# Projections moved from behind a unit's products to ahead of the last tile's single heads

## The diff under test

`product` takes a function, `within`, and calls it in the unit's last tile (`i == UT - 1`) after the four groups of three heads and ahead of the four single heads. For all sequences but the first, the projections of `planned[2 * j + 1]` are issued there, with the wait for `shift_ready` ahead of the one in unit 2. For the first sequence (b = 0) they stay behind the products. VectorE's, ScalarE's and GpSimd's programs are unchanged.

```diff
@@ -1204,10 +1204,13 @@
                         if step > 0:
                             last.then_inc(scores_done, 1)
 
-                def product(u, j):
+                def product(u, j, within):
+
                     for i in range(UT):
                         t = UT * j + i
                         for n in range(2 * GROUPS):
+                            if i == UT - 1 and n == GROUPS:
+                                within()
                             g = n % GROUPS
                             h, w, at = (HPG * g, 3 * S, 0) if n < GROUPS else (HPG * g + 3, S, 3 * S)
                             bank, first_col = score_place(i, g)
@@ -1332,17 +1335,26 @@
                                 pe.wait_ge(v_ready, 3 * (b - 1) + j + 1)
                         elif j == 0:
                             pe.wait_ge(first_sums.values_set, 4)
-                        product(u, j)
+                        later = planned[2 * j + 1]
+
+                        def within():
+                            if b > 0 and there(b + 1) and j == 2:
+                                pe.wait_ge(shift_ready, b + 2)
+                            for sequence, n in later if b > 0 else ():
+                                project(sequence, n)
+
+                        product(u, j, within)
                         if b == 0 and j == 0:
                             project_q(1)
                         if b == 0 and j == 2:
                             pe.wait_ge(bank_read, 4)
                             pe.wait_ge(terms_ready, 2)
                             sum_terms()
-                        if there(b + 1) and j == 2:
-                            pe.wait_ge(shift_ready, b + 2)
-                        for sequence, n in planned[2 * j + 1]:
-                            project(sequence, n)
+                        if b == 0:
+                            if j == 2:
+                                pe.wait_ge(shift_ready, 2)
+                            for sequence, n in later:
+                                project(sequence, n)
                         if b == B - 2 and j == NU - 1:
                             pe.wait_ge(bank_read, 6 * (B - 1))
                             pe.wait_ge(sel_ready, 1)
```

## The computation

```python
q = (Q @ Wq.T + bq).reshape(B, Sq, 16, 8).transpose(0, 2, 1, 3)   # B = 16, Sq = 56
k = (K @ Wk.T + bk).reshape(B, Sk, 16, 8).transpose(0, 2, 1, 3)   # Sk = 1500
v = (V @ Wv.T + bv).reshape(B, Sk, 16, 8).transpose(0, 2, 1, 3)
scores = jnp.einsum('bhqd,bhkd->bhqk', q, k) / jnp.sqrt(8) + mask
attn = jax.nn.softmax(scores, axis=-1)
out = jnp.einsum('bhqk,bhkd->bhqd', attn, v).transpose(0, 2, 1, 3).reshape(B, Sq, 128)
return out @ Wo.T + bo
```

## The kernel as it stood

| | before |
|---|---|
| time, median of 3 | 422.95 us |
| the profiled execution's own time | 422.49 us |
| its span | 420.9 us |
| TensorE matmul busy | 402.6 us (96%) |
| TensorE weight load busy | 314.3 us (75%) |
| ScalarE busy | 257.2 us (61%) |
| VectorE busy | 198.9 us (47%) |
| granted TensorE clock, mean | 0.993 |

### Profiler output for the unedited kernel

The page is one execution under the profiler, slowest core; times in us unless marked ns, Lnnn a source line. Parts: engine busy times, 40 slices in busy tenths (PEclk is TensorE's granted clock), DMA queues, the critical chain, the costliest instruction groups (busy, mean ns, idle before and its releaser), DMA issues.

```text
span 420.9 us, 17770 instructions
## 1 busy us (share of the span) xinstructions
PE 402.6 (96%) x8049; PEld 314.3 (75%) x8049; DVE 198.9 (47%) x496; ACT 257.2 (61%) x310; POOL 49.0 (12%) x62
## 2 busy tenths in 40 slices
PE   9988899999999999999999999999999999999992
PEld 5765577677677686686686686686879899999991
DVE  4587655445446446446446446444684421111114
ACT  5447656776776776776766766766685426444450
POOL 4401000000000000000000000404020024222003
PEclk9999999999999999999999999999999999999997
DMA  7600211220210210210211211013000031111001
GB/s 228 194 5 2 75 40 40 76 73 7 78 60 20 76 57 23 78 42 37 76 39 40 78 36 43 3 37 121 2 2 1 2 104 47 52 50 51 2 0 51
DMA packets 7102, 21.53 MB, mean 51 GB/s; under 512 B 1145, under 2 KB 3458, under 8 KB 7026
## 3 DMA queue, kind: packets, MB, share of 16 engines
q1 hardware_dynamic: 7026, 20.37, 14.9%
HBM read 19.91 MB, written 0.46 MB: 48 GB/s over the span
## 4 chain that ended last, share of the span: by engine, by line
PE 82%; issue 7%; DVE 5%; ACT 2%; POOL 1%; DMA 1%; POOLq 0%; ACTq 0%; DVEq 0%
PE ps L1199 20%; PE ps L1215 18%; PE ps L1053 10%; PE ps L1044 10%; PE ps L1990 8%; PE ps L1966 6%; PE ps L916 2%; ACT probs L1390 2%; PE ps L715 1%; PE ps L679 1%; DMA contexts_or_experts<-in_experts 1%; PE ps L724 1%; PE ps L659 1%; PE ps L706 1%; PE ps L1229 1%
## 5 line engine op out<-in xcount | busy, mean ns | idle before, releaser
L1390 ACT ACTIVATE probs<-ps,shift 125x896 f32<-125x896 f32 x192 | 179.5, 1006 | 79.4 <-PE ps L1199 79.4
L1199 PE MATMUL ps<-q_own,k_t 32*125 32x224 f32 x1536 | 93.1, 369 | 1.6 <-ACT probs L1390 1.6
L1199 PEld LDWEIGHTS ps<-q_own,k_t 32*125 32x125 f32 x1536 | 65.0, 181 | 38.5 <-ACT probs L1390 28.1
L1215 PEld LDWEIGHTS ps<-probs,values 125*32 125x32 f32 x3072 | 75.2, 110 | 19.0 <-issue 13.4
L1215 PE MATMUL ps<-probs,values 125*32 125x168 f32 (+1 forms) x3072 | 85.9, 260 | 0.2 <-ACT probs L1390 0.2
L2057 ACT ACTIVATE hid<-ps,b 128x512 f32<-128x512 f32 (+1 forms) x72 | 42.8, 637 | 46.5 <-PE ps L1966 46.5
L1990 PE MATMUL ps<-contexts_or_experts,hid 128*128 128x128 f32 x504 | 59.1, 275 | 1.0 <-DVE acc L2164 0.6
L1990 PEld LDWEIGHTS ps<-contexts_or_experts,hid 128*128 128x128 f32 x504 | 58.4, 192 | 1.9 <-ACT hid L2057 1.5
L1063 DVE COPY values<-ps 125x512 f32<-125x512 f32 x47 | 32.5, 692 | 45.9 <-PE ps L1053 45.1
L1053 PE MATMUL ps<-wts,contexts_or_experts 128*32 128x128 f32 (+1 forms) x1536 | 51.2, 274 | 0.5 <-DVE shift L1428 0.5
L1044 PE MATMUL ps<-contexts_or_experts,wts 128*32 128x500 f32 x384 | 49.1, 587 | 1.4 <-DVE q_t L1444 0.7
(11 more groups left out here) (161 smaller groups left out, 237.0 us busy)
## 6 DMA issues: line engine op xcount, KB each, us to landing
contexts_or_experts<-in_ctx_t SPq DMA_DIRECT2D x16, 750.0 KB, 4.3
contexts_or_experts<-in_experts SPq DMA_DIRECT2D x9, 512.0 KB, 3.5
x_and_y_cross<-in_mask SPq DMA_DIRECT2D x1, 656.2 KB, 10.7
const<-in_constants SPq DMA_DIRECT2D x1, 580.0 KB, 11.5
xt<-in_x_t SPq DMA_DIRECT2D x2, 224.0 KB, 2.8
xn<-in_x SPq DMA_DIRECT2D x1, 448.0 KB, 5.9
wts<-in_w_t SPq DMA_DIRECT2D x1, 384.0 KB, 4.8
out<-x_and_y_cross SPq DMA_DIRECT2D x1, 256.0 KB, 2.5
```

The source lines that it names most:

```text
L1199: last = nc.tensor.matmul(ps[0:KW, bank, at:at + GW], k_t[u][rows_, t * KW:(t + 1) * KW], q_own[u][rows_, :, :].rearrange("p h s -> p (h s ...
L1215: last = nc.tensor.matmul(ps[32 * g:32 * g + 32, OUT_BANK, at:at + w], values[u][0:KW, t, VC * h:VC * h + 32], probs[j % 2][0:KW, bank, fi ...
L1390: nc.scalar.activation(probs[j % 2][0:KW, 2 * pair:2 * pair + 2, :], ps[0:KW, 2 * pair:2 * pair + 2, 0:2 * GW], ACT.Exp, bias=shift[u][0:K ...
```

## On the chip

New time over old: 1.0167, so slower.

| | before | after |
|---|---|---|
| time, median | 423.06 us (6 runs) | 430.03 us (6 runs) |
| ratio | | 1.0167, 95% interval 1.0149 to 1.0185 |
| span of the profiled execution | 420.9 us | 427.8 us |
| granted TensorE clock, mean | 0.993 | 0.996 |
| one sequence in the steady stretch | 15.86 us | 16.42 us |

A forecast was written before the change was run, and what follows sets the result against it. TensorE was taken to bound the kernel where the change acts. 0.35 + 0.05 and half of 0.1 gave about 0.4 us a sequence, times 13, or 5.2 us: 428.0 us, from 423.4 to 431.0.

The forecast's parts named there:

- The chain by which the last unit pays: Last unit: product ends about 0.7 us later, delaying VectorE's split, the key copy and the next key projection.
- The size of that wait: At the next key projection: projection starts 0.20 us earlier, product ends about 0.7 us later, TensorE waits some 0.35 us.
- The sum: Per sequence: 0.35 + 0.05 over key projections and half of 0.1 give about 0.4 us; times 13, 5.2 us.
- No gain in the last unit itself: Last unit: projection's earlier end gives nothing back, as the scores behind it already wait for an exp.
- Unit 0 and unit 1: Unit 0: key projection can't start 0.20 us earlier, no gain, at worst 0.05 lost; unit 1's value projection alike, perhaps 0.1.
- Unit 2 neutral: Unit 2: the moved projection neither gains nor loses; no size given.
- The way to the other side: Single heads' loads hide under long key matmuls, 0.15 us at two projections a sequence, VectorE keeping up: 418.8 us; faster 0.12.

## Afterwards

### Why the direction and the cause were right, and which terms were too small

The change took the kernel from 423.06 to 430.03 us; 428.0 was predicted, with a range of 423.4 to 431.0. A sequence is worked in four units, 0 to 3; behind the last one VectorE splits the output bank in two steps and copies the key part that was projected last, which frees the one projection bank. The main cause of the 7 us is a wait of TensorE for the projection bank, which VectorE now empties too late, in the round behind each sequence's last unit (a round runs from one unit's scores to the next unit's): 0.45 us, in 13 sequences at most 5.9 us. It was shown three ways. With the last unit's projection alone put back behind its products the kernel took 424.49 us; with the last unit's projection alone moved it took 428.76; with the whole change kept and VectorE copying the keys ahead of splitting the output it took 424.23, while the same swap on the kernel before was worth nothing (423.09 against 422.99).

**The chain by which the last unit pays.** The prediction said that the product's end, once behind the projection, delays VectorE's split, the key copy behind it, and the next key projection. This held link by link. From the end of the product to the split were 0.18 us in both kernels (157.46 to 157.64, then 160.24 to 160.42, the end being that of the single heads' matmuls, 159.96 and 0.28), from the split to the key copy 0.82 (160.42 to 161.24), and from the copy's end to the next loads about 0.1 (161.97 to 162.08). The Trainium skill, "PSUM — Partial Sum Buffer", section "Engine vs sequencer instructions", says that VectorE's queue is strictly first in, first out. The trace after agrees: the key projection had ended at 160.14, and its copy started only at 161.24, behind the two steps of the split.

**The size of that wait: the step that was too small.** 0.35 us was forecast and 0.45 measured. The prediction let the product end 0.73 us later, taking the projection to be done 0.20 us sooner because eight weight loads were out of its way. Measured from the product's first load, its end went from 1.36 us (156.10 to 157.46) to 2.20 (158.04 to 160.24): 0.84 us. The loads did start earlier, 0.93 instead of 1.13 us behind the product's first, but the passes of three heads themselves run until 1.26, so the projection's matmuls moved up by 0.10 only: the eight passes of the single heads had cost TensorE 0.10 us, not the 0.20 of their loads. The slack at the next projection was about 0.39 us (the copy ended at 159.19, the handover takes 0.1, the loads came at 159.68), and 0.84 less 0.39 are the 0.45 measured. Over 13 sequences the missing 0.10 is 1.3 us of the 2.0 by which the forecast was low.

**The sum.** The other part of the miss is rounding. The terms 0.35, 0.05 and half of 0.1 make 0.45 us a sequence, which the prediction rounded down to 0.4 ahead of multiplying by 13; that is 0.65 us. (422.95 and 5.2 are 428.15 us, too, and not 428.0.) Unrounded, the terms would have given 428.8 us. With 0.56, as measured in the steady stretch, thirteen sequences give 430.3, a little over the 430.03 measured, as the first two lose less.

**No gain in the last unit itself.** The prediction gave nothing for the earlier end of the projection there, as the scores wait for an exp. The number held: that round took 3.48 us before and 3.49 after. The reason given was not what decided it. Sixteen of the scores' loads do wait for an exp, 0.18 us in both kernels (until 158.71, then 160.65), but the single heads now stand between the projection and the scores, and they give the 0.10 us back before the scores are reached. The chain shows it best with the bank's wait out of the way, in the kernel with the change and VectorE copying the keys first (start us, us, what; first the product before the change, ahead of the projection's 0.84 us at 157.46):

```profile
156.17 1.29 PE ps L1215 x48
```

```profile
156.55 1.19 PE ps L1218 x40
157.74 0.84 PE ps L1044 x8
158.58 0.10 PE ps L1218 x8
158.68 1.45 PE ps L1199 x24
```

Product and projection together took 2.13 us before (1.29 and 0.84), and take 2.13 in the new order (1.19, 0.84 and 0.10). Whether the exp would have held a gain back, had there been one, was not tried.

**Unit 0 and unit 1.** Predicted was no gain, since VectorE frees the bank just as the next projection wants it, and a loss of 0.05 us for each of the two units in the sum. Unit 0's third key part now waits 0.20 us for the bank and starts 1.97 us behind the second one's loads, as before (159.68 to 161.65, then 162.08 to 164.05), with eight passes left to do behind it: its round is longer by 0.07 us. Unit 1 lost 0.03. Together 0.10 us, as with the last unit put back, where a sequence took 15.96 us against 15.86. The two terms together held.

**Unit 2 neutral.** It has no such wait, and its round took 3.57 us in both kernels. So the new place is worth nothing even where TensorE is free to use it, there and in the last unit; whether units 0 and 1 would gain, were the bank free in time, was not tried.

**The way to the other side.** It wanted the single heads' loads to hide under the long key matmuls, 0.15 us each time, with VectorE keeping up. Half of it happened: four of the eight loads run under them (159.54), then the loader idles 0.29 us, and the other four come at 159.96, when the key matmuls are nearly over; the single heads end 0.10 to 0.15 us behind them. The Trainium skill, "TensorE: Matmul & The Clock Gate", section "The mechanism" of part 3, says that a weight load is pulled ahead of running matmuls when its group of rows doesn't conflict with theirs or it goes to the background buffer. The trace agrees for these four, which ran ahead. The section also says that a load overlaps running matmuls only when its row group differs; here the loads hold 125 rows and the key matmuls 128, so all their row groups are the same, and the measurement decides. That VectorE did not keep up is not the whole reason why the gain stayed out. Where it kept up, in unit 2 and in the last unit, whose moved projections have no wait for the bank, the rounds are no shorter either (3.57 and 3.57, 3.48 and 3.49): the single heads cost TensorE 0.10 us ahead of the projection and 0.10 behind it, so no 0.15 us were there to be hidden. In unit 0 the bank's wait of 0.20 us comes on top.

### What to carry to other kernels

Before moving work ahead of the instruction that signals, ask what that signal releases: here 0.84 us on a product's end went to VectorE in full, and 0.45 us of it, what the 0.39 us of slack did not take, was lost in every sequence. Where one engine empties two banks in turn, the copy that the critical engine will ask for next should stand first; that was free before the change and worth 5.8 us after it. And when work is moved up past other work, take the gain from the ends of the matmuls, not from the count of weight loads: 0.20 us of loads moved the projection by 0.10.

### What the runs showed of the hardware that was not expected

Loads of 32 columns behind long matmuls did not run ahead without limit. Behind a key projection, whose matmuls stream 500 columns, four loads of the single heads went under the running matmuls 0.29 us behind the projection's own loads, and four more only 0.29 us later again (159.54 and 159.96 for 0.13 us each). The two groups start 0.42 us apart, half of the 0.84 us that the projection's eight passes (two for each of the four matmuls in the program) take in the chain, so they line up with the two passes. That would fit one set of weights in waiting for each group of columns; this reading is an inference from the spacing, and no run tried it. And the order of a projection and the eight short passes made no difference to TensorE by itself: the round of unit 2 took 3.57 us either way.
